# Batch passes of 128, 128, 256, 256, 256 rows, pairs of 128-row blocks turned together, and ScalarE as issuer of the loads into x

**Profiler page.** The page is one execution under the profiler, slowest core; times in us unless marked ns, Lnnn a source line. Parts: engine busy times, 40 slices in busy tenths (PEclk is TensorE's granted clock), DMA queues, the critical chain, the costliest instruction groups (busy, mean ns, idle before and its releaser), DMA issues.

```text
span 427.9 us, 12416 instructions
## 1 busy us (share of the span) xinstructions
PE 402.8 (94%) x4612; PEld 280.7 (66%) x4612; DVE 307.5 (72%) x336; ACT 265.7 (62%) x1731; POOL 241.9 (57%) x260
## 2 busy tenths in 40 slices
PE   4588998969999999999999999999999999999997
PEld 3347888745767676767666767667667698974442
DVE  0125878666899999899999998899989878970000
ACT  1415689483597776575967765749587577761222
POOL 5777777777777777777777777777771000000000
PEclk9779999998999999999999999999999999999999
DMA  6897111123343333444333443333343200000000
GB/s 191 294 333 271 30 28 31 30 49 62 77 82 75 75 79 80 78 88 85 76 73 78 86 80 76 77 79 78 76 78 61 52 19 2 3 2 2 0 0 0
DMA packets 74110, 32.48 MB, mean 76 GB/s; under 512 B 59745, under 2 KB 67761, under 8 KB 74050
## 3 DMA queue, kind: packets, MB, share of 16 engines
q1 hardware_dynamic: 65314, 22.24, 20.7%
q0 software_dynamic: 8192, 8.40, 10.3%
q10 hardware_dynamic: 544, 1.05, 0.7%
HBM read 25.37 MB, written 6.30 MB: 74 GB/s over the span
## 4 chain that ended last, share of the span: by engine, by line
PE 69%; ACT 9%; issue 7%; DVE 7%; DMA 4%; POOL 3%; SPq 0%; DVEq 0%; ACTq 0%
PE t_ps L526 30%; PE acc L545 19%; PE t_ps L580 10%; PE t_ps L520 7%; ACT bprod L750 6%; DVE prod L658 5%; DMA gathered<-tbl_dram,idx 2%; ACT mixed L699 2%; POOL gathered L471 2%; PE tp L495 1%; PE tp L490 1%; DVE turned L680 1%; POOL xb L471 1%; DVE bprod L643 1%; ACT xt L699 1%
## 5 line engine op out<-in xcount | busy, mean ns | idle before, releaser
L658 DVE TENSOR_TENSOR prod<-t_ps,xt 128x1024 f32<-128x1024 f32 (+1 forms) x202 | 217.5, 1114 | 56.2 <-PE t_ps L526 51.3
L471 POOL DMA_INDIRECT gathered<-tbl_dram,idx x224 | 211.4, 944 | 68.3 <-issue 66.4
L526 PE MATMUL t_ps<-xt,kres 64*128 64x256 f32 (+1 forms) x2000 | 204.0, 347 | 11.3 <-ACT xt L699 4.6
L750 ACT ACTIVATE bprod<-bprod 128x64 f32<-128x64 f32 x768 | 183.9, 242 | 27.6 <-DVE bprod L643 25.0
L526 PEld LDWEIGHTS t_ps<-xt,kres 64*128 64x128 f32 x2000 | 159.2, 189 | 54.2 <-issue 22.8
L750 ACT ACTIVATION_READ_ACCUMULATOR bprod<-bprod 128x1 f32 x768 | 144.2, 188 | 0.0
L545 PE MATMUL acc<-prod,sel 128*32 128x256 f32 (+1 forms) x2000 | 99.3, 343 | 0.0
L545 PEld LDWEIGHTS acc<-prod,sel 128*32 128x32 f32 x2000 | 56.6, 110 | 36.6 <-issue 14.4
L643 DVE TENSOR_TENSOR bprod<-t_ps,xb 128x1024 f32<-128x1024 f32 x48 | 57.4, 1211 | 9.0 <-PE t_ps L520 5.2
L699 ACT ACTIVATE mixed<-xt 64x256 f32<-64x256 f32 (+2 forms) x140 | 55.2, 395 | 1.5
L520 PE MATMUL t_ps<-kres,xt 64*128 64x256 f32 x384 | 48.8, 383 | 0.7 <-ACT xt L699 0.5
(11 more groups left out here) (26 smaller groups left out, 56.1 us busy)
## 6 DMA issues: line engine op xcount, KB each, us to landing
kres<-kres_dram SPq DMA_DIRECT2D x9, 768.0 KB, 5.9
squares_dram<-turned SPq DMA_DIRECT2D x160, 32.0 KB
xt<-squares_dram SPq DMA_DIRECT2D x40, 128.0 KB
gathered<-tbl_dram,idx POOLq DMA_INDIRECT x224
squares_dram<-turned SPq DMA_DIRECT2D x64, 16.0 KB
xt<-squares_dram SPq DMA_DIRECT2D x16, 64.0 KB
pij<-w_pair_dram ACTq DMA_DIRECT2D x1, 512.0 KB, 4.2
pij<-w_dram ACTq DMA_DIRECT2D x1, 512.0 KB, 5.2
```

Source lines behind the costliest of these rows:

```text
L471: pool.indirect_dma_start(out=block_tile(b)[:, t, DIM * half:DIM * (half + 1)], out_offset=None, in_=tables[f], in_offset=bass.IndirectOff ...
L526: mm = pe.matmul(t_ps[:, i % TBUFS, h, s * rows:(s + 1) * rows], kres[64 * h:64 * h + 64, (first + s) * P:(first + s + 1) * P], xt[64 * h: ...
L658: last = nc.vector.tensor_tensor(to[:, :, s:s + at, :], t[:, :, s:s + at, :], factors(i, s, at), ALU.mult)
L750: last = nc.scalar.activation(x, x, ACT.Copy, accum_out=b_sums[:, p % 2, t, row:row + 1])
```

**Old kernel.**

| what | value |
|---|---|
| median time, three runs | 427.94 us |
| time of the profiled execution | 429.69 us |
| its span | 427.9 us |
| TensorE matmul busy | 402.8 us (94%) |
| VectorE busy | 307.5 us (72%) |
| ScalarE busy | 265.7 us (62%) |
| GpSimd busy | 241.9 us (57%) |
| mean granted TensorE clock | 0.984 |

**Computes.**

```python
e = stack([tbl_f[ids[:, f]] for f in range(32)], axis=1)       # 1024 x 32 x 64, 32 gathers
rows, cols = triu_indices(32, k=1)                             # 496 pairs of fields
p, q = e[:, rows, :], e[:, cols, :]
pij = einsum('bpe,dpe,bpd->bp', p, kernel, q)                  # 64 x 64 matrix per pair, then a dot product
z = pij @ W.T + b                                              # 496 -> 256
h = concatenate([z, dense_ctx], axis=1)                        # 272
h = maximum(h @ W_top1 + b_top1, 0)                            # 512
h = maximum(h @ W_top2 + b_top2, 0)                            # 256
y = h @ W_top3                                                 # 1
```

**Modification.** The passes become 128, 128, 256, 256, 256 rows instead of 128, 256, 256, 256, 128, and their places in `xt` change with them. TensorE transposes the 16 blocks of the first pass only (24 before). The 16 blocks of the second pass go by VectorE in pairs: two blocks of 128 rows share one slot of `turned` and one of `squares`, and are moved together, as one block of 256 rows is. The loads from `squares` into `xt` are issued by ScalarE, in its own loop, three macros behind the turn. In the passes of 256 rows the second of two adjacent B macros is put four macros later. Single tiles are transposed one by one with `[128, 128]` operands.

```diff
-PASS_ROWS = (128, 256, 256, 256, 128)
+PASS_ROWS = (128, 128, 256, 256, 256)
 NPASS = len(PASS_ROWS)
 PASS_AT = [sum(PASS_ROWS[:p]) for p in range(NPASS)]
 
-XT_AT = (0, 128, 384, 0, 256)
-XT_AFTER = (None, None, None, 1, 1)
-XT_ROWS = 640
+XT_AT = (0, 128, 256, 0, 256)
+XT_AFTER = (None, None, None, 1, 2)
+XT_ROWS = 512
...
-MACROS = [(p, s, HALF // PASS_ROWS[p]) for p in range(NPASS) for s in range(0, NSTEPS, HALF // PASS_ROWS[p])]
+
+B_APART = 4
+
+
+def macros():
+    out = []
+    for p in range(NPASS):
+        k = HALF // PASS_ROWS[p]
+        held = []
+        for s in range(0, NSTEPS, k):
+            if k == 2 and STEPS[s][0] == "B" and STEPS[s - 1][0] == "B" and not held:
+                held = [(p, s, k)] + [None] * B_APART
+                continue
+            out.append((p, s, k))
+            if held:
+                held.pop()
+                if len(held) == 1:
+                    out += held
+                    held = []
+        assert not held
+    return out
+
+
+MACROS = macros()
...
-TURNED = BLOCKS + 8
+TURNED = BLOCKS
...
+def loads():
+
+    out, b = [], TURNED
+    while b < NB:
+        out.append(tuple(range(b, b + 2 // tiles_in(b))))
+        b = out[-1][-1] + 1
+    return out
+
+
+LOADS = loads()
+LOAD_OF = {b: n for n, blocks in enumerate(LOADS) for b in blocks}
+
+
+IN_BEHIND = 3
+
+
+def slot_count(n, each):
+
+    return each * (n // YSLOTS + 1)
...
-    at = max(first - (4 if p else 1), PLACE[p * BLOCKS + 4 * w + 3], MIX_USES[n - 2][3] + 1 if n > 1 else 0)
+    at = max(first - (4 if p else 1), min(first, PLACE[p * BLOCKS + 4 * w + 3]), MIX_USES[n - 2][3] + 1 if n > 1 else 0, max(MIX_AT, default=0))
...
-            def move_out(b):
-                k = tiles_in(b)
-                sp.wait_ge(turned_ready, TURN_OF[b] + 1)
-                if b - YSLOTS >= TURNED:
-                    sp.wait_ge(moved[b % YSLOTS], slot_count(b - YSLOTS, 16))
+            def move_out(n):
+                sp.wait_ge(turned_ready, n + 1)
+                if n >= YSLOTS:
+                    sp.wait_ge(moved[n % YSLOTS], slot_count(n - YSLOTS, 16))
                 for q in range(4):
-                    sp.dma_start(squares[b % YSLOTS, :, :, 0:k, q, :].rearrange("k r t c -> r t k c"),
-                                 turned[32 * q:32 * q + 32, b % YSLOTS, 0:k, :].rearrange("r t (k c) -> r t k c", k=4),
-                                 ).then_inc(out_moved[b % YSLOTS], 16)
-
-            def move_in(b):
-                p, n = b // BLOCKS, b % BLOCKS
-                if XT_AFTER[p] is not None and n == 0:
-                    sp.wait_ge(prod_ready, last_macro(XT_AFTER[p]) + 1)
-                sp.wait_ge(out_moved[b % YSLOTS], slot_count(b, 64))
-                sp.dma_start(xt[:, n, XT_AT[p]:XT_AT[p] + PASS_ROWS[p]],
-                             squares[b % YSLOTS, :, :, 0:tiles_in(b), :, :].rearrange("k r t q c -> (k r) (t q c)"),
-                             ).then_inc(moved[b % YSLOTS], 16)
...
-            for b in range(TURNED, NB):
-                move_out(b)
-                behind = int(tiles_in(b) == 1)
-                if b - behind >= TURNED and tiles_in(b - behind) == tiles_in(b):
-                    move_in(b - behind)
-                if b % BLOCKS == 0 and b // BLOCKS >= 2:
-                    load_dense(b // BLOCKS - 2)
-            move_in(NB - 1)
+            for n, blocks in enumerate(LOADS):
+                move_out(n)
+                if blocks[0] % BLOCKS == 0 and blocks[0] // BLOCKS >= 2:
+                    load_dense(blocks[0] // BLOCKS - 2)
...
-            def turn(b):
-                dve.wait_ge(block_in[SLOT[b]], landed(b))
-                if b - YSLOTS >= TURNED:
-                    dve.wait_ge(out_moved[b % YSLOTS], slot_count(b - YSLOTS, 64))
-                k = tiles_in(b)
-                if b % BLOCKS < B_BLOCKS:
-                    for t in range(k):
-                        last = nc.vector.transpose(turned[:, b % YSLOTS, t, :], block_tile(b)[:, t, :])
+            def turn(n):
+                for b in LOADS[n]:
+                    dve.wait_ge(block_in[SLOT[b]], landed(b))
+                if n >= YSLOTS:
+                    dve.wait_ge(out_moved[n % YSLOTS], slot_count(n - YSLOTS, 64))
+                b = LOADS[n][0]
+                if tiles_in(b) == 2 and b % BLOCKS >= B_BLOCKS:
+                    last = nc.vector.transpose(turned[:, n % YSLOTS, :, :].rearrange("p t n -> p (t n)"),
+                                               block_tile(b).rearrange("p t n -> p (t n)"))
                 else:
-                    last = nc.vector.transpose(turned[:, b % YSLOTS, 0:k, :].rearrange("p t n -> p (t n)"),
-                                               block_tile(b)[:, 0:k, :].rearrange("p t n -> p (t n)"))
+                    for i, (b, t) in enumerate((b, t) for b in LOADS[n] for t in range(tiles_in(b))):
+                        last = nc.vector.transpose(turned[:, n % YSLOTS, i, :], block_tile(b)[:, t, :])
                 last.then_inc(turned_ready, 1)
...
+            def move_in(n):
+                p, b, k = LOADS[n][0] // BLOCKS, LOADS[n][0] % BLOCKS, len(LOADS[n])
+                if XT_AFTER[p] is not None and b == 0:
+                    act.wait_ge(prod_ready, last_macro(XT_AFTER[p]) + 1)
+                act.wait_ge(out_moved[n % YSLOTS], slot_count(n, 64))
+                act.dma_start(xt[:, b:b + k, XT_AT[p]:XT_AT[p] + PASS_ROWS[p]],
+                             squares[n % YSLOTS].rearrange("k r (b t) q c -> (k r) b (t q c)", b=k),
+                             ).then_inc(moved[n % YSLOTS], 16)
...
+                for n in TURNS_BEFORE.get(i - IN_BEHIND, ()):
+                    move_in(n)
```

More of the change, by code:

```diff
@@ L207 @@
 YSLOTS = 4
-def slot_count(b, each):
-    return each * sum(1 for i in range(TURNED, b + 1) if i % YSLOTS == b % YSLOTS)
+def loads():
[9 more added lines that the diff above has]
+    return each * (n // YSLOTS + 1)
 def event_places():
@@ L224, in event_places, with step @@
     before, pre, post, e, pe, dve = {}, {}, {}, 0, 8.0, 8.0
-    turns, turn, done, there = {}, TURNED, [], {}
+    turns, turn, done, there = {}, 0, [], {}
     def due(e):
         return lands[EVENTS[e][1][-1]] if EVENTS[e][0] == "x" else 0
+    def step(i):
+        return 0.9 if MACROS[i][2] == 2 else 1.0
     for i in range(NM):
-        ahead = needs(min(i + 6, NM - 1))
-        while turn < NB and (turn <= ahead or (lands[turn] + 1 <= dve and not turns.get(i))):
+        ahead = needs(min(i + TBUFS, NM - 1))
+        while turn < len(LOADS) and (LOADS[turn][0] <= ahead or (lands[LOADS[turn][-1]] + 1 <= dve and not turns.get(i))):
             turns.setdefault(i, []).append(turn)
-            dve = max(dve, lands[turn]) + 0.2 + 0.13 * tiles_in(turn)
-            there[turn] = dve + way
+            dve = max(dve, lands[LOADS[turn][-1]]) + 0.46
+            there |= {b: dve + way for b in LOADS[turn]}
             turn += 1
@@ L240, in event_places @@
             e += 1
-        pe = max([pe, there.get(needs(i), 0)] + done[-TBUFS:][:1] * (i >= TBUFS)) + 0.86
-        dve = max(dve, pe + 0.2) + 1.14
+        pe = max([pe, there.get(needs(i), 0)] + done[-TBUFS:][:1] * (i >= TBUFS)) + step(i)
+        dve = max(dve, pe + 0.2) + 1.16
         done.append(dve + 0.1)
@@ L253, in event_places @@
                 e += 1
-    assert e == len(EVENTS) and turn == NB
+    assert e == len(EVENTS) and turn == len(LOADS)
     return before, pre, post, turns
@@ L260 @@
 PLACE |= {EVENTS[e][1][-1]: i + 1 for at in (EVENTS_PRE, EVENTS_POST) for i, es in at.items() for e in es}
-PLACE |= {b: i + 5 for i, bs in TURNS_BEFORE.items() for b in bs}
-TURN_OF = {b: n for n, b in enumerate(range(TURNED, NB))}
+PLACE |= {b: i + 5 for i, ns in TURNS_BEFORE.items() for n in ns for b in LOADS[n]}
 MIX_USES = []
@@ L409, in _ @@
                 sp.dma_start(free_rows(w_eff, g), w1[row:row + FREE_ROWS, :]).then_inc(w_eff_in, 16)
-            def move_out(b):
-                k = tiles_in(b)
-                sp.wait_ge(turned_ready, TURN_OF[b] + 1)
-                if b - YSLOTS >= TURNED:
-                    sp.wait_ge(moved[b % YSLOTS], slot_count(b - YSLOTS, 16))
-                for q in range(4):
-                    sp.dma_start(squares[b % YSLOTS, :, :, 0:k, q, :].rearrange("k r t c -> r t k c"),
-                                 turned[32 * q:32 * q + 32, b % YSLOTS, 0:k, :].rearrange("r t (k c) -> r t k c", k=4),
-                                 ).then_inc(out_moved[b % YSLOTS], 16)
-            def move_in(b):
-                p, n = b // BLOCKS, b % BLOCKS
-                if XT_AFTER[p] is not None and n == 0:
-                    sp.wait_ge(prod_ready, last_macro(XT_AFTER[p]) + 1)
-                sp.wait_ge(out_moved[b % YSLOTS], slot_count(b, 64))
-                sp.dma_start(xt[:, n, XT_AT[p]:XT_AT[p] + PASS_ROWS[p]],
-                             squares[b % YSLOTS, :, :, 0:tiles_in(b), :, :].rearrange("k r t q c -> (k r) (t q c)"),
```

(19 more changed lines are left out.)

**Outcome.** New time over old: 1.0362, so slower.

The kernel after takes 443.62 us (median of five runs, 442.76 to 446.65) against 427.94 us before: ratio 1.0362, 95% interval 1.0333 to 1.0391, so 15.7 us slower. The forecast was 421.5 us. Of the kernel after, the execution whose trace is shown is the longest of its five, 446.65 us; that of the kernel before took 429.69 us.

A forecast was written before the change was run, and what follows sets the result against it. TensorE and VectorE together bound the steady pace, the gathers the early part. Gains of 3 us (starvation) and 3.5 us (spaced B macros), transposes even, sum to 6.5 us off 427.94: 421.5 us, range 412 to 429.

The forecast's parts named there:

- The starvation would move one pass later and shrink by 3 us: Start of first 256-row pass, some 7 us lost to late gathers: starting 31 macros later regains 3 us.
- Taking transposes off TensorE would be even, 2 us against 2 us: Eight 256-row blocks' PE transposes leave the path, about 2 us, against about 2 us more VectorE turns.
- ScalarE would lag without losing throughput: ScalarE may wait at each load, 5.3 us turn to load against 4.1, but catches up between blocks every 5 us.
- The way to the other side: ScalarE's waits delay B sums and `pij` copies 1.2 us per wide-pass group, 47 us, a third unhidden: about 437 us.
- Spaced B macros would gain 3.5 us: Less VectorE waiting for ScalarE and evener TensorE feed: about 0.02 us on each of 186 macros, 3.5 us.
- the 5 us per wide block: Gathers take 1.25 us each, so a 256-row block comes every 5 us.

**Why the prediction was wrong.**

The prediction was 421.5 us, 6.5 us faster; measured were 443.62 us against 427.94 us, 15.7 us slower. The main cause is the new order of passes, together with the way through VectorE, `squares` and `xt` on which it sends the whole second pass: with the loads issued by SyncE in both, the new passes took 436.80 us and the old ones 427.64 us, 9.2 us apart (some 3 us either way, an estimate from the intervals of the two ratios). The second cause is ScalarE as issuer of the loads: giving them back to SyncE, with the new passes kept, took the kernel from 443.62 to 436.80 us, and from 442.15 to 437.27 us where the turns stood at least six macros ahead. (The kernel before took 427.94 us beside the 443.62 us, 428.96 us beside the other three of these with the new passes, and 428.16 us beside the old ones.) The split holds for this order of steps and is not a sum of independent costs: in the kernel before, ScalarE as issuer alone cost 46 us. Nor is it shown how much of the 9.2 us is the order itself and how much the eight wide blocks that TensorE no longer transposes, since both changed together.

One block's way, the ninth of the first wide pass, in the kernel before and then in the kernel after (start us, length us):

```profile
90.01 0.45 DVE L680 STREAM_TRANSPOSE turned<-gathered 128x256 f32<-128x256 f32 x1 [4.18 <-DMA gathered<-tbl_dram,idx]
...
94.78 0.36 SPq L426 DMA_DIRECT2D xt<-squares_dram  x1
```

```profile
142.69 0.43 DVE L704 STREAM_TRANSPOSE turned<-gathered 128x256 f32<-128x256 f32 x1
...
147.05 0.33 ACTq L744 DMA_DIRECT2D xt<-squares_dram  x1
```

- **The starvation would move one pass later and shrink by 3 us: wrong in size and sign.** I counted when gathers land, and not how a block gets from there into `xt`. The first starved wide pass needs its ninth block. In the kernel before, the eight blocks ahead of it were transposed by TensorE, and the DRAM way began with the ninth, idle until then: landed and turned at 90.0 us, loaded at 94.8, TensorE on it at 96.8, 6.8 us after it had landed. In the kernel after, that block lands at about 131 us (an estimate: 100 gathers of 1.25 us from 3.87, and 2.4 us to land), but is turned at 142.7, loaded at 147.0 and used at 149.3, 18 us after it had landed. Its turn stands in VectorE's program behind products that wait for an earlier block, so a late block delays later turns. How much this adds is not shown: eight of the pass's first ten turns put 2 to 5 macros earlier gave 433.90 us against 437.27, with intervals that meet. With SyncE as issuer the same stretch suffers from its rounds: 6.8 us for a pair in the second pass, where a pair arrives every 5 us. At macro 80, in the first wide pass, the new passes are 12 us later than the old ones (165 against 153 us, both with SyncE), TensorE has waited 14.5 us for loads into `xt` against 2.6, and VectorE is busy for only 17.4 of the 30 us from 120 to 150, against 27.7. The kernel after is 7 us late at that macro (161 us, 154 in the kernel before); with the turns at least six macros ahead it is 2 us late (156), so the delay at the start of the wide pass hangs on turns and issuer too, and not on the order alone.
- **Taking transposes off TensorE would be even, 2 us against 2 us: wrong step.** VectorE's busy time rose by 2.7 us, near the 2 us forecast; TensorE's did not fall but rose by 3.2 us, at a mean granted clock of 0.969 against 0.984. Above all, the sum compared engine time where latency counted. A wide block by VectorE took 6.8 us from turn to use (90.0 to 96.8 us in the kernel before), while four transposes on TensorE, two wide blocks' worth, took 0.66 us there and the copy behind them 0.57 to 0.60.
- **ScalarE would lag without losing throughput: wrong.** It waited 68.7 us before its loads, and the work behind those waits was needed: a load issued 8.1 us after its turn, for which TensorE stood idle 4.2 us, and a copy of `pij` for which it stood idle 3.3 us at 219 to 222.5 us. From macro 80 to 245 the kernel took 237 us with ScalarE and 224 with SyncE; up to macro 80 ScalarE as issuer was 4 us ahead, which SyncE's serial rounds would explain. In the kernel before, the same part alone made 474.98 us of 428.96. The way to the other side that I named, late B sums and `pij` copies behind ScalarE's waits and 437 us, had this mechanism but not its sizes: it counted 1.2 us at each of 39 groups, 47 us, of which 16 would show, where the trace has 29 waits of 2.4 us in the mean and 8.3 at most, 68.7 us, for some 5 to 7 us of time. It also left out the larger cause, the way of the blocks. The Trainium skill's page "DMA: Bandwidth & Descriptors", section "Anatomy of one DMA — SWDGE (gpsimd) path", says that DMA engines don't wait on semaphores, that the issuing sequencer does so before it dispatches; the trace agrees for ScalarE's queue, with its 63.7 us of waits ahead of `bprod` work. Its section "Rules for kernel authors" advises to issue early, compute, and wait late; three macros, 4.1 us at the old pace, were not late enough for a way of at least 4.35 us from turn to load.
- **Spaced B macros would gain 3.5 us: too much.** With the old passes and the loads by SyncE, the spacing, the pairs and the new placing of turns together gave 427.64 against 428.16 us, 0.5 us, and the interval of the ratio reaches 1. Undisturbed stretches did not get quicker either: five macros took 1.32 us each in the kernel after, and six macros 1.33 each in the kernel before; the old mean of 1.38 holds its slower stretches too.
- **What held:** the 5 us per wide block, and that the start of the wide passes and ScalarE's place in the way were the points to look at.

Still open: what the new passes would cost if TensorE transposed the second pass, or with a way that neither sits through landings nor waits for the next turn, and why ScalarE as issuer costs 46 us in the old kernel and 5 to 7 in the new one.

**What to carry to other kernels.**

When work is starved by its input, compare the arrival at the engine that uses it, not at the engine that fetches it: add every turn, landing wait, issue and place in an in-order program on the way. A transpose that costs TensorE a microsecond can be cheaper than one that costs it none, if the latter adds several microseconds at the start of a pass. Before a waiting issue moves to a busy engine, list what stands behind it in that program and who needs it, and check in the trace that the awaited event is over when the engine gets there.

**What the runs showed of the hardware.**

Four writes of one block mostly take 2.5 us to issue on SyncE's queue (0.6 us each), in two rounds of the second pass 3.7 us. With the new passes and SyncE's loads, the next load goes out 1.4 to 3.6 us after the last write is issued, when all four have landed. In the second pass, whose pairs of blocks cross the way, that was over 3 us for three of the eight pairs; I had reckoned with the 5.3 us of one wide block for the whole way. The granted clock fell with the holes, but not in step with them: from 120 to 150 us it was 0.89 with 21.6 us of TensorE work (new passes, SyncE's loads), 0.94 with 20.8 us in the kernel after, and 1.00 with 29.6 us (old passes).
